# Layer-norm statistics of the later tiles on VectorE, and the D*x term through TensorE, in a selective-scan kernel on eight cores

## The chip, the cores and the metric

The kernel runs on all 8 NeuronCores of one Trainium2 chip as one program; core c works on batch c/2 and on one half of the 4096 channels, and the cores exchange nothing. The metric is the device time in microseconds of the slowest core, the median of several executions. The cores form two dies, 0 to 3 and 4 to 7.

## The reference, cut to what matters

The input x is (4, 2048, 4096) in float32. With N = 16 states, rank 128, 64 experts and the top 8 of them:

```python
xn  = layernorm(x)                       # over the 4096 channels, no scale or bias
xp  = xn @ x_proj_w.T                    # 160 columns: dt_in (128), B (16), C (16)
dt  = softplus(dt_in @ dt_proj_w.T + dt_proj_b)
h_t = exp(dt_t * A) * h_(t-1) + dt_t * B_t * xn_t      # for each channel and each of 16 states
y_t = sum_n h_t[n] * C_t[n] + D * xn_t
p   = softmax(xn @ router_weight + router_bias); w = top 8 of p
out = x + y + xn * sum(w) + (w scattered to 64) @ expert_bias
```

So out = xn * (1/rstd + sum(w) + D) + mean + scan part + expert part, and this is how both kernels put it together: 1/rstd + sum(w) is a number for each time step (called `ws` in the kernel), D one for each channel.

## The kernel before, in words

Each core takes its 2048 time steps in 4 blocks (k) of 512, each block's own 2048 channels in 16 groups of 128 (g runs over the 64 groups of all blocks), and each group's 16 states in 8 pairs (j). One step q of the main loop (512 in all) is one pair of states of one group. The loop is written out by hand; every engine has its own program and they meet at counting semaphores. In a step

- ScalarE makes two decays `exp(dt*A)` of 128x512 (act_exp, L713), after it has copied the last column of step q-2 into the carried state `hst` (L698);
- TensorE makes dt*x*B of the next step in one of two PSUM buffers `be` by matrix products with diagonals (pe_b, L459);
- VectorE scans both states (dve_scan, L848), reading `be` from PSUM;
- GpSimd multiplies by C (pool_c, L935), and TensorE adds the result into `acc` with an identity, two steps later (pe_s, L484).

The rings are short: three buffers for the decays and for the scans, five for the products. Once a group, GpSimd makes u = dt*x (pool_u, L922, at j = 3), TensorE transposes it (L432, j = 4), ScalarE copies it to `uts` (L674, j = 5), and the next group's pe_b reads that. At j = 1 and 2 TensorE and ScalarE make the next dt (L425, L665, L668). At j = 4 ScalarE writes f1 = ws + D for the group (act_f, L684, two 128x256), at j = 6 GpSimd multiplies it by x (pool_f, L942), and VectorE adds `acc` to it for the output (dve_fin, L865, at j = 2 of the next group).

A block needs layer norm, projection and router for its 512 time steps, in four tiles of 128. For block 0 this is done ahead of the loop. For the others the work is laid into the loop of the block before: `slots` gives tile c of the next block at step s of this block (0 to 127) the phase s - 28*c. Phases 0 to 7: one statistics pass each on ScalarE, four sums and four sums of squares over 1024 columns, each an ACTIVATE with an accumulator (act_stats, L542). Phase 8: mean, variance and 1/std from them in seven small ScalarE steps (act_chain). Phases 9 to 12: normalisation in place, 1024 columns each (act_norm, L572). Phases 13 to 22: 32 transposes and 32 projection products on TensorE (L383, L403), copied out by ScalarE (act_ev, phases 14 to 21). Phases 23 to 28: softmax, top 8 and the two small transposes. Ahead of the loop the statistics are made by VectorE already (dve_bn, L788 and L791, eight pieces of 512 columns and a merge), and there act_norm waits for a VectorE step that makes -mean/std (L883). In the last block there are no tiles.

## Time and profile before

Three runs gave 1738.35, 1735.79 and 1735.88 us, median 1735.88. The profiled execution took 1737.91 us. Its slowest core is core 5, with a span of 1736.4 us; the others have 1723.7 to 1731.7.

| core 5 | busy us | share | instructions |
|---|---|---|---|
| TensorE products (PE) | 1377.5 | 79% | 18064 |
| VectorE (DVE) | 1362.4 | 78% | 1305 |
| ScalarE (ACT) | 1232.4 | 71% | 2734 |
| GpSimd (POOL) | 1367.0 | 79% | 648 |

Four engines are about equally busy, and none is full. What each share hides is the stage: there is a stretch ahead of the loop (133 us), three blocks with tiles, and a last block without. DMA engines are busy for about a quarter of the span. The mean TensorE clock granted is 0.957 of full speed.

### The profile page before, as it was taken

To read this page: it belongs to the slowest core of one execution; us is meant where nothing else is said; L and a number is where in the kernel's file an instruction comes from. 1 tells how busy PE (TensorE), PEld (TensorE's weight loads), DVE (VectorE), ACT (ScalarE), POOL (GpSimd) and SP (SyncE) were. 2 spreads that over 40 slices of the span, in tenths; PEclk is the share of its full clock that TensorE was granted. 3 is DMA by queue.
4 is the path that set the end of the run, shared out by engine and by line. 5 is a ranking of instruction groups with operands and counts; after the bars stand their busy time and mean duration, and the time that the engine had idled before them with its cause. 6 is when DMAs were issued, how large, how long until landed. Compare 5 with 4: busy or idle time off the path is not lost.

```text
span 1736.4 us, 49641 instructions; the slowest of 8 cores (1723.7 to 1736.4 us)
## 1 busy us (share of the span) xinstructions
PE 1377.5 (79%) x18064; PEld 954.2 (55%) x18064; DVE 1362.4 (78%) x1305; ACT 1232.4 (71%) x2734; POOL 1367.0 (79%) x648
## 2 busy tenths in 40 slices
PE   1447978788877888878787787978888788888887
PEld 1335656565655565555565565655555566565664
DVE  3437788778788878777878778878878798998997
ACT  2459687777759868687876978768786855655654
POOL 2007878788878879787878888878787899999998
PEclk9669999999999999999999999999999999999999
DMA  8464313122225222213132431312121411111110
GB/s 241 132 169 122 99 32 105 32 77 66 57 77 135 50 81 50 87 36 102 32 106 64 100 92 51 84 47 62 27 56 38 126 39 38 39 38 38 39 39 19
DMA packets 123601, 126.84 MB, mean 73 GB/s; under 512 B 75298, under 2 KB 108706, under 8 KB 120994
## 3 DMA queue, kind: packets, MB, share of 16 engines
q1 hardware_dynamic: 123362, 123.67, 26.2%
q8 instruction: 148, 2.42, 0.6%
q14 instruction: 91, 0.75, 0.2%
HBM read 89.81 MB, written 33.82 MB: 71 GB/s over the span
## 4 chain that ended last, share of the span: by engine, by line
PE 29%; issue 20%; ACT 20%; DVE 15%; POOL 11%; DMA 4%; DVEq 1%; ACTq 1%; SPq 0%; POOLq 0%
DVE ring L848 13%; PE be L459 10%; PE acc L484 9%; ACT ring L713 8%; POOL ring L935 6%; POOL us L922 4%; ACT bd L656 3%; DMA xt_sb<-x 3%; PE scr L383 3%; PE scr L432 2%; PE fpj L403 2%; ACT dump L542 2%; ACT xt_sb L572 1%; ACT dts L665 1%; ACT hst L698 1%
## 5 line engine op out<-in xcount | busy, mean ns | idle before, releaser
L848 DVE TENSOR_TENSOR_SCAN ring<-ring,hst,be 128x512 f32<-128x512 f32 x1024 | 1241.2, 1264 | 291.1 <-ACT ring L713 201.9
L935 POOL TENSOR_TENSOR ring<-ring,crep 128x1024 f32<-128x1024 f32 x512 | 1205.3, 2372 | 245.7 <-DVE ring L848 241.6
L459 PE MATMUL be<-bd,uts 64*128 64x128 f32 x8192 | 615.9, 291 | 116.0 <-DVE ring L848 114.1
L713 ACT ACTIVATE ring<-dts,a_neg 128x512 f32<-128x512 f32 x1024 | 671.7, 710 | 22.5 <-DVE ring L848 22.1
L459 PEld LDWEIGHTS be<-bd,uts 64*128 64x128 f32 x8192 | 521.2, 193 | 275.8 <-issue 275.0
L484 PE MATMUL acc<-ring,idf 64*64 64x256 f32 x8192 | 575.0, 397 | 9.8 <-POOL ring L935 9.7
L484 PEld LDWEIGHTS acc<-ring,idf 64*64 64x64 f32 x8192 | 271.1, 135 | 147.4 <-issue 39.6
L922 POOL TENSOR_TENSOR us<-dts,xnt 128x512 f32<-128x512 f32 x64 | 81.5, 1273 | 86.4 <-DMA xnt<-xns 86.4
L674 ACT ACTIVATE uts<-scr 128x512 f32<-128x512 f32 x64 | 38.1, 596 | 124.5 <-PE scr L432 124.5
L665 ACT ACTIVATE dts<-scr,bvec_sb 128x512 f32<-128x512 f32 x64 | 43.6, 681 | 94.2 <-PE scr L425 94.2
L585 ACT ACTIVATE xn<-scr 128x512 bf16<-128x512 f32 x96 | 57.3, 596 | 74.7 <-PE fpj L403 63.0
L432 PE MATMUL scr<-idf,us 128*128 128x128 f32 x256 | 42.5, 291 | 84.0 <-POOL us L922 84.0
L542 ACT ACTIVATE dump<-xt_sb 128x1024 bf16<-128x1024 f32 x96 | 100.3, 1044 | 0.2
L403 PE MATMUL fpj<-wcat,xn 128*128 128x224 bf16 x512 | 75.2, 272 | 26.5 <-DVE stg L824 18.2
L432 PEld LDWEIGHTS scr<-idf,us 128*128 128x128 f32 x256 | 28.1, 146 | 112.1 <-issue 112.1
L698 ACT ACTIVATE hst<-ring 128x2 f32<-128x2 f32 x384 | 74.6, 194 | 16.3 <-DVE ring L848 15.9
L383 PE MATMUL scr<-idf,xt_sb 128*128 128x128 f32 x384 | 62.3, 285 | 25.5 <-ACT dts L665 14.8
L942 POOL TENSOR_TENSOR f<-f,xnp 128x512 f32<-128x512 f32 x64 | 81.7, 1277 | 0.0
L572 ACT ACTIVATE xt_sb<-xt_sb,mom 128x1024 f32<-128x1024 f32 x64 | 77.5, 1229 | 2.5 <-DVE mom L883 2.5
L383 PEld LDWEIGHTS scr<-idf,xt_sb 128*128 128x128 f32 x384 | 40.2, 140 | 59.1 <-issue 59.1
L403 PEld LDWEIGHTS fpj<-wcat,xn 128*128 128x128 bf16 x512 | 48.6, 101 | 42.4 <-issue 39.4
L383 PE MATMUL be<-idf,xt_sb 128*128 128x128 f32 x128 | 26.8, 356 | 39.6 <-ACT xt_sb L572 39.6
(79 smaller groups left out, 576.7 us busy)
## 6 DMA issues: line engine op xcount, KB each, us to landing
xt_sb<-x SPq DMA_DIRECT2D x16, 2048.0 KB, 8.7
xns<-stg SPq DMA_DIRECT2D x128, 128.0 KB, 2.4
xnt<-xns SPq DMA_DIRECT2D x64, 256.0 KB, 3.4
crep<-bcs SPq DMA_DIRECT2D x32, 512.0 KB, 5.5
xnp<-xns SPq DMA_DIRECT2D x128, 128.0 KB, 3.2
out<-f SPq DMA_DIRECT2D x128, 128.0 KB, 2.5
ring<-wcat SPq DMA_DIRECT2D x1, 3584.0 KB, 20.6
crep<-dtw SPq DMA_DIRECT2D x1, 1024.0 KB, 28.8
```

The source lines that it names most:

```text
L383: ti = T.transpose(out[:, m * 128 : (m + 1) * 128], xt_of(r)[:, (4 * i + m) * 128 : (4 * i + m + 1) * 128], idf[:])
L403: mi = T.matmul(fpj[:, 0:224], half(xn16, i & 1)[:, m * 128 : (m + 1) * 128], wc3[:, dc, :], start=(dc == 0), stop=False, skip_group_check ...
L432: ti = T.transpose(scr[:, c * 128 : (c + 1) * 128], half(us, g & 1)[:, c * 128 : (c + 1) * 128], idf[:])
L459: mi = T.matmul(be[q & 1][:, h * 512 + c * 128 : h * 512 + (c + 1) * 128], half(uts, g & 1)[h * 64 : h * 64 + 64, c * 128 : (c + 1) * 128] ...
L484: mi = T.matmul(acc[h * 64 : h * 64 + 64, ch * 512 : ch * 512 + HT], idf[ch * 64 : ch * 64 + 64, ch * 64 : ch * 64 + 64], half(hC[q % 5], ...
L542: A.activation(dump[:], xt_of(r)[:, m * 1024 : (m + 1) * 1024], AF.Copy if p < 4 else AF.Square, bias=0.0, scale=1.0, accum_out=part[:, (r ...
L572: A.activation(x1, x1, AF.Identity, bias=mo(r, 6), scale=mo(r, 5)).then_inc(a_n, 1)
L698: A.activation(hst[:, dc * N + 2 * j : dc * N + 2 * j + 2], src, AF.Copy, bias=0.0, scale=1.0).then_inc(a_he, 1)
L713: A.activation(half(aE[q % 3], i), half(dts, g & 1), AF.Exp, bias=0.0, scale=a_neg[:, n : n + 1]).then_inc(a_ex, 1)
L848: V.tensor_tensor_scan(out, half(aE[q % 3], i), b, hst[:, n : n + 1], Op.mult, Op.add).then_inc(v_sc, 1)
L922: G.tensor_tensor(half(us, g & 1).rearrange("p (c h t) -> p h c t", c=NTT, h=2), half(dts, g & 1).rearrange("p (h c t) -> p h c t", c=NTT, ...
L935: G.tensor_tensor(hC[q % 5], hE[q % 3], crep[:, j * 1024 : (j + 1) * 1024], Op.mult).then_inc(g_c, 1)
```

## The change

1. The statistics of the later tiles move from ScalarE to VectorE. In phases 0 to 7 VectorE does one piece of 512 columns behind the two scans of the step (dve_bn(r, m)), and in phase 7 the merge. ScalarE has no statistics pass any more.
2. ScalarE's chain (now one for all tiles, also ahead of the loop) starts from VectorE's mean and variance: four small steps in place of seven. In the loop it sits in phase 9, and the normalisation in phases 10 to 13. Ahead of the loop the VectorE step L883 goes.
3. The transposes of a tile wait for the quarter that they read, not for all four (pe_tr).
4. D*x leaves f1: sixteen 128x64 matrices `idd` with D on the diagonal are made once by VectorE ahead of the loop, and at j = 0 of each group TensorE adds four products of 64x256 into `acc` (pe_s). act_f goes; pool_f multiplies x by `ws` straight away, read twice through a stride of zero.
5. The reload of `xnt` (sp_xn) waits also for the products that read it; sp_ws waits for pool_f in place of act_f. The helpers for the kinds of steps go, with code that was never reached.

The core of the diff (renamed waits and deleted unused code left out):

```diff
@@ pe_tr @@
-            if i == 0:
-                T.wait_ge(a_n, 4 * (r + 1))
+            T.wait_ge(a_n, 4 * r + i // 2 + 1)
@@ pe_s, at j == 0 @@
+            T.wait_ge(l_xn[g & 1], 16 * (g // 2 + 1))
+            for ch in (0, 1):
+                for h in (0, 1):
+                    T.matmul(acc[h * 64 : h * 64 + 64, ch * 512 : ch * 512 + HT],
+                             idd[ch * 64 : ch * 64 + 64, dc * 64 : dc * 64 + 64],
+                             half(xnt, g & 1)[ch * 64 : ch * 64 + 64, h * HT : (h + 1) * HT],
+                             start=False, stop=False)
@@ sp_xn @@
             SY.wait_ge(g_u, g - 1)
+            SY.wait_ge(p_s, (g - 2) * NJ + 1)
@@ ScalarE @@
-    def act_stats(r, p):
...
     def act_chain(r):
...
+        A.wait_ge(v_bn0, r + 1)
+        A.activation(mo(r, 4), mo(r, 1), AF.Ln, bias=eps_sb[:, 0:1], scale=1.0).then_inc(a_st, 1)
+        A.activation(mo(r, 3), mo(r, 0), AF.Copy, bias=0.0, scale=-1.0).then_inc(a_st, 1)
+        A.wait_ge(a_st, 3 * r + 1)
         A.activation(mo(r, 5), mo(r, 4), AF.Exp, bias=0.0, scale=-0.5).then_inc(a_st, 1)
-        A.wait_ge(a_st, n0 + 14)
-        A.activation(mo(r, 6), mo(r, 0), AF.Copy, bias=0.0, scale=mo(r, 5)).then_inc(a_e1, 1)
+        A.wait_ge(a_st, 3 * r + 3)
+        A.activation(mo(r, 6), mo(r, 3), AF.Copy, bias=0.0, scale=mo(r, 5)).then_inc(a_e1, 1)
-    def act_f(g):
...
@@ scalar_program, in the loop @@
-            if j == 4:
-                act_f(g)
...
-                if 0 <= ph < 8:
-                    act_stats(r, ph)
-                if ph == 8:
+                if ph == 9:
                     act_chain(r)
-                if 9 <= ph < 13:
-                    act_norm(r, ph - 9)
+                if 10 <= ph < 14:
+                    act_norm(r, ph - 10)
@@ VectorE @@
+    def dve_bn(r, m):
+        if m == 0:
+            V.wait_ge(l_x[r & 1], 16 * (r // 2 + 1))
+            if r:
+                V.wait_ge(v_bn0, r)
+        vi = V.bn_stats(bns[:, m * 6 : m * 6 + 6], xt_of(r)[:, m * 512 : (m + 1) * 512])
+        if m == 7:
+            vi.then_inc(v_st0, 1)
+            V.wait_ge(v_st0, r + 1)
+            V.bn_aggr(mo2(r), bns[:]).then_inc(v_bn0, 1)
@@ vector_program @@
+        V.wait_ge(v_set, 1)
+        V.wait_ge(l_set, 64)
+        for dc in range(NDC):
+            V.tensor_scalar(idd[:, dc * 64 : (dc + 1) * 64], id64[:], dvec[:, dc : dc + 1], None, Op.mult)
...
             for r, ph in slots(q):
+                if 0 <= ph < 8:
+                    dve_bn(r, ph)
@@ pool_f @@
-        G.wait_ge(a_f, g + 1)
+        if g >= 2:
+            G.wait_ge(l_out[g & 1], 32 * (g // 2))
         G.wait_ge(l_xp[g & 1], 32 * (g // 2 + 1))
-        G.tensor_tensor(half(f1, g & 1), half(f1, g & 1), half(xnp, g & 1), Op.mult).then_inc(g_f, 1)
+        G.tensor_tensor(pair(half(f1, g & 1)),
+                        wsb[:, (k & 1) * HT : (k & 1) * HT + HT].unsqueeze(1).to_broadcast([128, 2, HT]),
+                        pair(half(xnp, g & 1)), Op.mult).then_inc(g_f, 1)
```

How the change stands on the engines. ScalarE, kernel before, steps 4 to 6 of the first block (phases 4 to 6 of the first tile): L713 are the decays, L542 the statistics passes, L684 writes f1, L674 copies `uts`, L698 saves the state.

```order
L713 ACTIVATE ring<-dts,a_neg 128x512 x2
L684 ACTIVATE f<-wsb,dvec_sb 128x256 x2
L542 ACTIVATE dump,part<-xt_sb 128x1024
L698 ACTIVATE hst<-ring 128x2
L713 ACTIVATE ring<-dts,a_neg 128x512 x2
L674 ACTIVATE uts<-scr 128x512
L542 ACTIVATE dump,part<-xt_sb 128x1024
L698 ACTIVATE hst<-ring 128x2
```

The same place in the changed kernel: L659 are the decays, L638 copies `uts`, L644 saves the state.

```order
L659 ACTIVATE ring<-dts,a_neg 128x512 x2
L644 ACTIVATE hst<-ring 128x2
L659 ACTIVATE ring<-dts,a_neg 128x512 x2
L638 ACTIVATE uts<-scr 128x512
L644 ACTIVATE hst<-ring 128x2
L659 ACTIVATE ring<-dts,a_neg 128x512 x2
```

The statistics and f1 are gone, so that only decays, the state and the copy are left in these steps.

VectorE, kernel before, from the last steps ahead of the loop to the second output add of the loop (the list calls the scan L848 a SCALAR_TENSOR_TENSOR; L865 is the output add):

```order
L811 SCALAR_TENSOR_TENSOR wdt<-smx 128x1
L812 TENSOR_SCALAR wdt<-e,smx 128x64
L848 SCALAR_TENSOR_TENSOR ring<-ring,hst,be 128x512 x21
L865 TENSOR_TENSOR f<-acc,f 128x512
L848 SCALAR_TENSOR_TENSOR ring<-ring,hst,be 128x512 x16
L865 TENSOR_TENSOR f<-acc,f 128x512
```

The same place in the changed kernel (L787 is the scan, L729 a statistics piece, L733 the merge, L794 the output add; six more pieces stand between in the same manner):

```order
L753 SCALAR_TENSOR_TENSOR wdt<-smx 128x1
L754 TENSOR_SCALAR wdt<-e,smx 128x64
L787 SCALAR_TENSOR_TENSOR ring<-ring,hst,be 128x512 x2
L729 BN_STATS bns<-xt_sb 128x6
...
L787 SCALAR_TENSOR_TENSOR ring<-ring,hst,be 128x512 x2
L729 BN_STATS bns<-xt_sb 128x6
L733 BN_AGGR mom<-bns 128x2
L787 SCALAR_TENSOR_TENSOR ring<-ring,hst,be 128x512 x5
L794 TENSOR_TENSOR f<-acc,f 128x512
```

Behind each of the first eight pairs of scans stands one piece, and the merge behind the eighth.

TensorE, kernel before, around the first products into `acc`: L425 makes dt, L459 makes `be`, L474 is the expert part, L484 adds a product of GpSimd.

```order
L425 MATMUL scr<-xp,dtw 128x512
L459 MATMUL be<-bd,uts 128x128 x8
L474 MATMUL acc<-wd,eb 64x256 x4
L484 MATMUL acc<-ring,idf 64x256 x8
L459 MATMUL be<-bd,uts 128x128 x8
```

The same place in the changed kernel (L414 makes dt, L443 makes `be`, L458 is the expert part, L464 the new products, L472 adds a product of GpSimd):

```order
L414 MATMUL scr<-xp,dtw 128x512
L443 MATMUL be<-bd,uts 128x128 x8
L458 MATMUL acc<-wd,eb 64x256 x4
L464 MATMUL acc<-xnt,idd 64x256 x4
L472 MATMUL acc<-ring,idf 64x256 x8
L443 MATMUL be<-bd,uts 128x128 x8
```

Four products of the shape that L484 has come in ahead of the next `be`.

## Rows read from the trace of the kernel before

**Rows 1.** Groups by line: busy, mean ns of one, idle before.
```profile
L922 POOL TENSOR_TENSOR us<-dts,xnt 128x512 f32<-128x512 f32 x64 | 81.5, 1273 | 86.4 <-DMA xnt<-xns 86.4
...
L684 ACT ACTIVATE f<-wsb,dvec_sb 128x256 f32<-128x256 f32 x128 | 57.3, 495 | 0.0
...
L788 DVE BATCH_NORM_STATS2 bns<-xt_sb 128x6 f32<-128x512 f32 x32 | 19.4, 678 | 27.3 <-DMA xt_sb<-x 27.3
...
L791 DVE BATCH_NORM_AGGREGATE mom<-bns 128x2 f32<-128x48 f32 x4 | 1.5, 371 | 0.4
```
**Rows 2.** Busy time by stretch: the second and the last block.
```profile
551.83:968.53 416.70, 340.40 (x4521) 235.36 (x4518) 333.46 (x300) 324.87 (x753) 339.63 (x161) 0.98 0.27 73
...
1382.98:1725.80 342.82, 301.58 (x4213) 205.78 (x4210) 312.75 (x272) 199.93 (x333) 334.46 (x158) 0.98 0.15 39
```
**Rows 3.** VectorE's waits, 133 to 1383 us: total, times, longest.
```profile
DVE ring L848 <- ACT ring L713: 201.9, 192, 3.8
```
**Rows 4.** Busy time by stretch: phases 0 to 7, first tile; four tiles' sum.
```profile
551.83:575.05 23.22, 17.88 (x259) 12.01 (x255) 19.76 (x18) 21.60 (x46) 19.53 (x9) 1.00 0.28 86
...
sum 96.58, PE 79.11 PEld 54.08 DVE 79.01 ACT 81.61 POOL 81.62; mean PE 19.78 PEld 13.52 DVE 19.75 ACT 20.40 POOL 20.40
```
**Rows 5.** ScalarE in order of time, phases 5 to 8 of that tile.
```profile
567.67 0.60 ACT L674 ACTIVATE uts<-scr 128x512 f32<-128x512 f32 x1 [1.29 <-PE scr L432]
...
570.53 1.04 ACT L542 ACTIVATE dump<-xt_sb 128x1024 bf16<-128x1024 f32 x1
...
571.66 1.32 ACT L713 ACTIVATE ring<-dts,a_neg 128x512 f32<-128x512 f32 x2
```
**Rows 6.** VectorE in order of time, the same tile, then phase 2 of the second.
```profile
557.74 0.67 DVE L865 TENSOR_TENSOR f<-acc,f 128x512 f32<-128x512 f32 x1
558.32 1.27 DVE L848 TENSOR_TENSOR_SCAN ring<-ring,hst,be 128x512 f32<-128x512 f32 x1
...
570.32 7.17 DVE L848 TENSOR_TENSOR_SCAN ring<-ring,hst,be 128x512 f32<-128x512 f32 x6 [1.79 <-ACT ring L713]
...
648.85 3.64 DVE L848 TENSOR_TENSOR_SCAN ring<-ring,hst,be 128x512 f32<-128x512 f32 x3 [3.06 <-ACT ring L713]
```
**Rows 7.** Busy time by stretch: phases 8 to 13, first tile; four tiles' sum.
```profile
575.05:593.41 18.36, 14.10 (x205) 9.80 (x201) 15.29 (x14) 16.70 (x37) 16.96 (x10) 1.00 0.17 45
...
sum 71.33, PE 55.60 PEld 38.75 DVE 59.82 ACT 65.13 POOL 64.80; mean PE 13.90 PEld 9.69 DVE 14.96 ACT 16.28 POOL 16.20
```
**Rows 8.** Busy time by stretch: phases 14 to 22 of the same tile.
```profile
593.41:623.20 29.79, 27.57 (x357) 19.66 (x353) 22.58 (x19) 21.59 (x45) 23.42 (x11) 1.00 0.36 95
```
**Rows 9.** TensorE in order of time, in that stretch.
```profile
609.37 1.09 PE L484 MATMUL acc<-ring,idf 64*64 64x256 f32 x16
610.39 0.66 PE L383 MATMUL scr<-idf,xt_sb 128*128 128x128 f32 x4
```
**Rows 10.** ScalarE in order of time, phases 8 to 10: chain and first normalisation.
```profile
575.24 0.19 ACT L550 ACTIVATE dump<-part 128x4 bf16<-128x4 f32 x1
...
578.70 1.23 ACT L572 ACTIVATE xt_sb<-xt_sb,mom 128x1024 f32<-128x1024 f32 x1
```
**Rows 11.** VectorE in order of time: router steps ahead of the loop, then inside.
```profile
66.69 0.22 DVE L811 SCALAR_TENSOR_TENSOR wdt<-smx 128x1 f32<-128x1 f32 x1
...
628.72 0.20 DVE L798 MAX8 smx<-xpn 128x8 f32<-128x64 f32 x1
...
636.23 2.12 DVE L811 SCALAR_TENSOR_TENSOR wdt<-smx 128x1 f32<-128x1 f32 x1
```
**Rows 12.** GpSimd in order of time, at the last two of these.
```profile
626.98 4.67 POOL L935 TENSOR_TENSOR ring<-ring,crep 128x1024 f32<-128x1024 f32 x2
...
635.96 2.37 POOL L935 TENSOR_TENSOR ring<-ring,crep 128x1024 f32<-128x1024 f32 x1 [1.67 <-DVE ring L848]
```
**Rows 13.** Ahead of the loop: VectorE and ScalarE in order of time.
```profile
56.00 4.84 DVE L788 BATCH_NORM_STATS2 bns<-xt_sb 128x6 f32<-128x512 f32 x8 [9.09 <-DMA xt_sb<-x]
...
100.83 0.60 ACT L585 ACTIVATE xn<-be 128x512 bf16<-128x512 f32 x1 [1.03 <-PE be L383]
```

More of the change, by code:

```diff
@@ L25 @@
 HT = TB // 2
-def kind(q):
-    return TYPES[q % NJ]
-def kinds_before(q, t):
-    return (q // NJ) * TYPES.count(t) + TYPES[: q % NJ].count(t)
 def scratch_order():
@@ L106, in build_program @@
     a_neg = sb("a_neg", [128, NDC * N])
[L107 removed]
+    dvec = sb("dvec_sb", [128, NDC])
+    idd = sb("idd", [128, NDC * 64])
     bvec = sb("bvec_sb", [128, NDC])
@@ L118, in build_program @@
     xt = sb("xt_sb", [128, 2 * D])
-    dump = sb("dump", [128, 1024], BF16)
-    part = sb("part", [128, 2 * 8])
     bns = sb("bns", [128, 8 * 6])
@@ L204, in mo, with mo2 @@
         return mom[:, (r & 3) * 8 + i : (r & 3) * 8 + i + 1]
+    def mo2(r):
+        return mom[:, (r & 3) * 8 : (r & 3) * 8 + 2]
     def diag_of(j, c):
@@ L274, in sp_reload @@
             SY.wait_ge(l_bc[1], 32 * (k + 1))
-        if k and kind(q) == "E":
-            SY.wait_ge(g_c, kinds_before(q + 1, "E"))
-        elif k:
-            SY.wait_ge(v_cd, 2 * kinds_before(q + 1, "Y"))
+        if k:
+            SY.wait_ge(g_c, q + 1)
         SY.dma_start(crep[:, j * 1024 : (j + 1) * 1024],
@@ L842, in dve_scan @@
             if q >= 3:
-                if kind(q - 3) == "E":
-                    V.wait_ge(g_c, kinds_before(q - 2, "E"))
+                V.wait_ge(g_c, q - 2)
                 if (q - 3) // NJ // NDC < NK - 1:
                     V.wait_ge(a_he, q - 2)
-        out = half(hE[q % 3], i) if kind(q) == "E" else b
-        V.tensor_tensor_scan(out, half(aE[q % 3], i), b, hst[:, n : n + 1],
-                             Op.mult, Op.add).then_inc(v_sc, 1)
-    def dve_c(q, i):
-        g, j = divmod(q, NJ)
-        if g % NDC == 0 and i == 0:
-            V.wait_ge(l_c[j], 16 * (g // NDC + 1))
-        if i == 0 and q >= 5:
-            V.wait_ge(p_s, q - 4)
-        V.wait_ge(v_sc, 2 * q + i + 1)
-        V.tensor_tensor(half(hC[q % 5], i), be[q & 1].rearrange("p (t n) -> p n t", n=2)[:, i, :],
-                        crep[:, (2 * j + i) * TB : (2 * j + i + 1) * TB], Op.mult).then_inc(v_cd, 1)
+        V.tensor_tensor_scan(half(hE[q % 3], i), half(aE[q % 3], i),
+                             be[q & 1].rearrange("p (t n) -> p n t", n=2)[:, i, :],
+                             hst[:, n : n + 1], Op.mult, Op.add).then_inc(v_sc, 1)
     def dve_fin(g):
@@ L994 @@
             dvec=np.ascontiguousarray(
-                np.tile(np.asarray(L0_attn_D, np.float32)[sl].reshape(2 * NDC, 64).T, (2, 1))),
+                np.asarray(L0_attn_D, np.float32)[sl].reshape(NDC, 128).T),
             bvec=np.ascontiguousarray(
```

111 lines of the change are left out of this document (23 added, 88 removed).

## The prediction

> **What bounds the kernel now.** I read the busy time by stretch first. It tells two regimes apart. The last block, without tiles, lasts 342.8 us, and GpSimd is busy for 334.5 of them [rows 2]: there the two-input products bind. A block with tiles lasts 416.7 us, with GpSimd at 339.6, TensorE at 340.4, VectorE at 333.5 and ScalarE at 324.9: nobody is full, so the 74 us on top come from engines that take turns. Next, VectorE's waits over the three blocks: 201.9 us in 192 waits were ended by the decays of ScalarE (L713) [rows 3]. Such a wait names who came last, not who was slow; so I cut one block into the phases of its tiles and asked in each what ScalarE itself did.
>
> - Phases 0 to 7 (statistics): 96.6 us for the four tiles, and ScalarE is busy for 81.6 [rows 4]. In order of time its passes and decays lie back to back: decays start at 571.66, the pass before them at 570.53 [rows 5]. ScalarE binds here, but for one wait of 1.29 us for the transposed u.
> - Phases 8 to 13 (chain, normalisation): 71.3 us, ScalarE 65.1 [rows 7]. ScalarE binds here too.
> - Phases 14 to 22 (transposes, projection): 29.8 us in the first tile, TensorE busy for 27.6 and ScalarE for 22.6 [rows 8]. TensorE binds; ScalarE's late decays are an effect, because it waits for transposes.
> - Phases 23 to 27: a chain of small steps through all engines. The change leaves it alone.
>
> **The change part by part.** All times are of core 5 in the profiled execution (span 1736.4 us, 1737.9 with what lies around it; the median of the runs is 1735.9, 2.0 less). I work with differences, and apply them to the median.
>
> *Statistics.* Removed: 96 passes. 570.53 to 571.66 [rows 5] holds one, 1.04 us, its accumulator read and the state copy, less their overlaps; I take 1.13 us for each. Added: 96 pieces and 12 merges on VectorE. A piece takes 678 ns, eight in a row take 4.84 us, so one every 0.60; a merge 0.37 [rows 1, 13], 0.45 with its wait for the pieces. What does VectorE have free? Six scans in a row take 7.17 us, so one every 1.18 and 2.36 for a step [rows 6]. With a piece a step needs 2.96. Eight steps need 23.7, the output add 0.58 (557.74 to 558.32 [rows 6]) and the merge 0.45, together 24.7. The first tile's stretch took 23.2 [rows 4]: it gets 1.5 us longer, since the bound passes from ScalarE to VectorE. The gap for u is no longer on top: behind the scans of j = 3 come GpSimd's product and u (2.4 [rows 12] and 1.3 [rows 1]), transposes (about 0.65), the copy (0.60 [rows 5]) and the first decay with its signal (about 1.0), with the signals between some 6.2 us until the scan of j = 6 may start, and VectorE now needs 0.6 + 2 * 2.96 = 6.5 for what stands between. I find the other three tiles the same way from their scan starts. In the second and fourth, phases 0 to 3 hold a gap for late decays, 3.06 us in the second [rows 6] (the chain of u, and a pass behind it); the pass goes, the pieces fill the rest: no change; phases 4 to 7 get 1.5 longer. The third has a longer gap from the router steps before it and comes out 0.3 shorter. Sum for a block: 1.5 + 1.5 - 0.3 + 1.5 = +4.2 us.
>
> *Chain, normalisation, f1.* The chain had seven steps: from its start at 575.24 to the normalisation at 578.70 are 3.5 us [rows 10], of which the decays (1.32 [rows 5]) take all but 2.1. The new one has four steps, two behind a wait: I take 1.2. Where f1 (495 ns, two per group, 0.8 us together [rows 1]) falls into these phases it goes as well. But ScalarE cannot run ahead to use the time: decays of step q wait for the state copy of step q-2, so for its scans, which leaves a lead of some 1.4 us. In this I take the new chain at 1.2 and a normalisation at 1.13 (1.23 less its overlap [rows 10]). I laid the new ScalarE program out against scans every 2.36: in the first tile, from the start of phase 8 to that of phase 14, it needs 17.1 us where 18.4 were needed [rows 7]; in the second 16.0 for 17.2. The floor by GpSimd is six products of 2.34 (4.67 for two [rows 12]) and one u or f1: 15.3. Four tiles: -5.0 us a block. Outside these phases f1 is on the path once more a block, at its end, where ScalarE makes the next block's diagonals: -0.8. Elsewhere it lies beside waits for TensorE: nothing.
>
> *D*x on TensorE.* Four more products of 64x256 in float32 a group, half of what a step adds with L484: sixteen instructions there take 1.02 us from their start to the next group (609.37 to 610.39 [rows 9]), so 0.51 here, 64 times, 33 us of work. In phases 14 to 22 it is paid in full, and each tile has one j = 0 that falls into them: 4 * 0.51 = +2.1 a block. Elsewhere a step leaves TensorE some 0.6 us or more, and one late `be` is caught up; I count nothing. If that cover were missing everywhere it would be 48 * 0.51 = 24 us in three blocks; in the last block GpSimd covers it with five products in the ring.
>
> *Ahead of the loop.* The sixteen diagonals on VectorE delay the first statistics by about 1 us; the first projection waits for the weights until 32 us anyway. Tiles 1 and 2 hang on the load of x (statistics start when it lands, 9.09 us idle before 56.00 [rows 13]) and the order on VectorE behind it: earlier transposes change nothing. Only in the last tile does ScalarE's first copy wait for transposes, 1.03 us [rows 13]; that goes, the chain costs 0.3 more: -0.7. The first steps of the loop, where ScalarE also makes diagonals, gain 0.9. GpSimd's product with a stride of zero I take at its old price, 1.28 us; the bounds are -0.1 and +0.6 (half again as long), 64 times, so -6 to +38, and the value is that of the nearest row, u, whose operands are read in four dimensions and which takes the same time. The new wait of sp_xn ends some 20 us before its data are used: nothing.
>
> *What the trace doesn't show* is a statistics piece beside a GpSimd product. The nearest rows point both ways. The router's L811, 128x1 with two operands in SBUF, takes 0.22 us ahead of the loop and 2.12 inside, where a GpSimd product started 0.27 us before it [rows 11, 12]: it waits that out. MAX8, with one operand in SBUF, takes 0.20 inside another such product. A piece reads one operand, so I take no wait. Bounds for a piece: 0 and 1.3 us (half a product).
>
> The Trainium skill has the rule behind it (GPSIMD Engine Reference, Key points): GpSimd shares its SBUF interfaces with VectorE and contends with instructions that use both ports or have two SBUF inputs. A statistics piece at 678 ns for 512 columns is no faster than one column a cycle at the clock that the skill gives (VectorE: DVE Perf Modes, Specifications), so by that rule it would not wait and the sum would stay as it is. The trace's L811 agrees with the rule.
>
> *Sum.* A block: +4.2 - 5.0 - 0.8 + 2.1 = +0.5; three blocks +1.5, first steps -0.9, ahead of the loop -0.7, last block 0. Together -0.1 us, which is no change: 1735.9 less 0.1. I take 1735.
>
> **The rivals.**
>
> *A. The relief of ScalarE reaches further* (faster). 201.9 us of VectorE's waiting ended with decays [rows 3], and ScalarE loses 96 * 1.13 + 64 * 0.8 = 160 us. For it: in two of the stretches ScalarE binds, and later stretches start with less delay. Against it: the same stretches get VectorE's 58 us. If a third of the remaining excess of phases 8 to 22 in each block (about 25 us over GpSimd's floor) went too: 3 * 7 = 21 us less, 1714 to 1722.
>
> *B. TensorE is the next bound* (slower). TensorE has 340.4 us of work in a block of 416.7, and gets 8.2 more. If each D*x costs its 0.51 in three blocks, not in a quarter of the groups, that is 18 us more, and the gap for u stays on top of the pieces in half of the twelve statistics stretches, 6 * 0.6: 1757. It decides from the point where TensorE's lead over VectorE is under half a microsecond at j = 2. Against it: in phases 0 to 7 steps get longer, and TensorE gets slack.
>
> *C. The pieces wait for GpSimd as L811 does* (slower). VectorE starts a piece when its scan ends and GpSimd's product waits for the scan's signal, so the piece comes first, but behind u and f1 the product is late and the piece waits 1.3: two in a tile and a little, 2.8 * 12 = 34 us, 1770. By the upper bound, 96 * 1.3 = 125 us.
>
> *D. The change does less than it says*: f1 gone but GpSimd's product longer by its upper bound. In the last block GpSimd is the bound, 16 * 0.6 = 10 us, and some of it in the others: 1750.
>
> **How the numbers follow.** What a measurement can tell from no change is about 0.2%, 3.5 us. Forecast (sum near zero, own range 1727 to 1743): 0.50, of which 0.14 faster, 0.29 same, 0.07 slower, as my hand layout more likely missed a gain of ScalarE's than a loss. A 0.23, faster. B 0.14, C 0.07, D 0.06, slower, with a little of B and D inside 0.2%: 0.02. Together faster 0.37, same 0.31, slower 0.32. The range leaves out the far parts of A, B and C: 1714 to 1757.
>
> **What would show it.** In the profile after: the group of statistics in the loop near 0.68 us each (C: over 1 us); phases 0 to 7 of the four tiles near 100.8 us in place of 96.6, with VectorE near full; phases 8 to 13 near 66.3 in place of 71.3; phases 14 to 22 half a microsecond longer for each tile; the last block at 343 with f1's product at 1.28; the first scan at 132.5 in place of 133.2. VectorE's waits for decays should fall by about 60 us, and that alone must not be taken for a gain, because pieces stand in their place. I am wrong if phases 14 to 27, which I leave alone, move by more than 1 us a tile, or if the pieces wait.

## The result, and the profile after

The changed kernel takes 1757.1 us (median of 4 runs, 1755.3 to 1758.7) against 1735.8 for the kernel before on the same chip: ratio 1.012, 95% interval 1.010 to 1.014. It is slower by 21.3 us; I had forecast no change, 1735, with a range of 1714 to 1757.

The single instructions that I priced cost about what I had taken. These are groups by line of the changed kernel, core 0 (busy, mean ns of one | idle before), the answers to [rows 1]:

```profile
L853 POOL TENSOR_TENSOR us<-dts,xnt 128x512 f32<-128x512 f32 x64 | 81.1, 1268 | 87.7 <-DMA xnt<-xns 87.7
...
L638 ACT ACTIVATE uts<-scr 128x512 f32<-128x512 f32 x64 | 38.3, 598 | 171.2 <-PE scr L421 171.2
...
L729 DVE BATCH_NORM_STATS2 bns<-xt_sb 128x6 f32<-128x512 f32 x128 | 83.6, 672 | 29.1 <-DMA xt_sb<-x 29.1
...
L877 POOL TENSOR_TENSOR f<-wsb,xnp 128x512 f32<-128x512 f32 x64 | 81.5, 1274 | 0.0
```

A statistics piece takes 672 ns in the loop as well, and GpSimd's product with a stride of zero takes 1274 ns, like u. Two rivals are gone with these two rows. What has grown is ScalarE's idle time ahead of the copy of the transposed u, to 171.2 us. The kernel before, core 5:

```profile
L674 ACT ACTIVATE uts<-scr 128x512 f32<-128x512 f32 x64 | 38.1, 596 | 124.5 <-PE scr L432 124.5
```

VectorE's waits for decays in the changed kernel, core 0 (total, times, longest), to be held against [rows 3]:

```profile
DVE ring L787 <- ACT ring L659: 178.9, 139, 14.2
```

The longest of them, 14.2 us, stands ahead of the first scan; the rest is 164.7 us, where the kernel before had 201.9.

Next, the second block by stretch, core 0 (window, length, busy time of each engine, TensorE's granted clock, DMA share, GB/s). The block itself; then phases 0 to 7 of its four tiles as a sum, phases 8 to 13 of the first tile and the sum, and phases 14 to 22 of all four tiles and the sum. They answer [rows 2, 4, 7, 8].

```profile
556.32:979.09 422.77, 350.19 (x4646) 241.31 (x4648) 351.38 (x337) 278.15 (x637) 339.60 (x161) 0.97 0.26 72
...
sum 99.65, PE 81.23 PEld 56.22 DVE 98.14 ACT 56.20 POOL 87.16; mean PE 20.31 PEld 14.06 DVE 24.54 ACT 14.05 POOL 21.79
...
581.27:599.95 18.68, 14.28 (x201) 9.56 (x203) 15.10 (x14) 13.83 (x27) 16.11 (x8) 1.00 0.18 45
...
sum 69.61, PE 56.12 PEld 37.92 DVE 59.09 ACT 53.52 POOL 62.12; mean PE 14.03 PEld 9.48 DVE 14.77 ACT 13.38 POOL 15.53
...
599.95:634.02 34.07, 29.84 (x353) 21.10 (x355) 22.44 (x20) 20.68 (x43) 22.22 (x11) 0.90 0.30 82
692.70:723.24 30.54, 28.66 (x374) 20.49 (x374) 23.23 (x22) 21.77 (x45) 24.64 (x13) 1.00 0.43 103
787.28:818.87 31.59, 28.24 (x349) 20.06 (x349) 22.36 (x20) 20.56 (x43) 21.92 (x11) 0.95 0.29 76
877.68:908.09 30.41, 28.53 (x370) 20.39 (x373) 23.15 (x20) 21.81 (x45) 24.70 (x13) 1.00 0.39 105
sum 126.61, PE 115.27 PEld 82.05 DVE 91.18 ACT 84.81 POOL 93.47; mean PE 28.82 PEld 20.51 DVE 22.79 ACT 21.20 POOL 23.37
```

ScalarE's busy time in the block fell from 324.9 to 278.2 us, and the block got 6 us longer. Phases 14 to 22 show where: the second and fourth tile take 30.5 and 30.4 us, but the first takes 34.1 where it took 29.8 [rows 8], and TensorE's granted clock there is 0.90 on the mean instead of 1.00.

To see which kernel pays where, I cut every profiled execution in the same way from the starts of VectorE's scans, and took means over all eight cores. Each number below but the first column is a mean over the cores. The phases are in us for one block, four tiles added (blocks 0 to 2, block 0 being the first); "14-22, 1+3" is the mean stretch of a first or third tile, "first scan" the time at which the loop starts.

```
kernel                        median   0-7    8-13   14-22   14-22,1+3   first scan
before                        1735.8   96.3   71.4   121.3   30.1        129.8
changed                       1757.1   99.8   69.5   126.5   32.8        132.3
statistics only               1755.0  100.5   69.5   124.6   31.8        130.0
D*x only                      1734.3   96.3   71.2   121.8   30.4        129.9
changed, all four pieces      1748.8   99.9   69.5   124.1   31.6        130.7
changed, xnp later            1729.6   99.7   69.5   118.7   28.9        131.4
changed, 4 staging buffers    1728.0   99.7   69.4   118.6   28.9        129.8
changed, TensorE kept busy    1746.5   99.8   69.5   123.5   31.3        131.7
before, xnp later             1729.3   96.3   71.4   119.8   29.4        129.3
D*x only, xnp later           1729.4   96.3   71.2   120.7   29.9        129.7
before, xnp later, u early    1696.8   92.7   69.3   118.0   28.9        129.1
stats only, both moves        1697.6   99.6   64.4   117.3   28.5        129.9
D*x only, both moves          1689.4   91.2   66.3   120.4   29.7        129.5
changed, both moves           1700.2   99.2   63.5   118.7   28.9        130.7
```

Before to changed, a block: +3.5, -1.9, +5.2, and nothing in phases 23 to 27 (75.9 both) or in the last 16 steps (50.5 and 50.4): +6.8, three times 20.4. The last block gives 1.7 back (342.5 to 340.8), the first scan is 2.5 later: 21.2 us, which is the loss.

**What happens in the first tile.** Here is the second block. ScalarE in order of time in the changed kernel, core 0 (start, us, engine, line, operation, out<-in, count, idle before and what ended it):

```profile
608.88 0.60 ACT L550 ACTIVATE xn<-scr 128x512 bf16<-128x512 f32 x1 [0.69 <-PE fpj L392]
611.90 0.60 ACT L555 ACTIVATE stg<-scr 128x512 f32<-128x512 f32 x1 [2.42 <-DMA xns<-stg]
```

The fourth staging copy waits 2.42 us for a transfer, the spill of the second (there are two staging buffers). SyncE's queue at that time, and GpSimd:

```profile
606.21 1.26 SPq L289 DMA_DIRECT2D xnp<-xns  x2
607.56 5.91 SPq L235 DMA_DIRECT2D xns<-stg  x6
...
604.87 1.27 POOL L877 TENSOR_TENSOR f<-wsb,xnp 128x512 f32<-128x512 f32 x1
```

The second spill (L235) is issued at 607.56. Its staging copy had ended 3.9 us earlier, at 603.7, but in SyncE's program it stands behind the load of xnp, and that load waits until GpSimd has made f (604.87 to 606.14). GpSimd's f hangs on VectorE's scans, and not on ScalarE, so however early ScalarE is, the spill leaves no earlier: 7.6 us after the scan of phase 14 (599.95 here, 593.41 before [rows 8]), before and after the change. TensorE behind it:

```profile
612.64 0.38 PE L414 MATMUL scr<-xp,dtw 128*128 128x512 bf16 x1 [1.74 <-ACT stg L555]
614.53 1.09 PE L372 MATMUL scr<-idf,xt_sb 128*128 128x128 f32 x4 [1.51 <-ACT dts L629]
615.41 0.95 PE L392 MATMUL fpj<-wcat,xn 128*128 128x224 bf16 x4
616.29 2.08 PE L443 MATMUL be<-bd,uts 64*128 64x128 f32 x16
```

And the busy time by stretch behind these waits:

```profile
613.90:620.70 6.80, 6.17 (x48) 4.38 (x52) 4.73 (x5) 3.03 (x6) 2.36 (x1) 0.50 0.29 64
```

TensorE idles 1.74 us, works 0.38, idles 1.51, and then its granted clock is 0.50 for 6.8 us, which is the level of 1.2 GHz: sixteen matmuls of `be` take 2.08 us, against 1.16 at full clock. The same place in the kernel before, core 5: the spills, the fourth staging copy, and TensorE.

```profile
601.05 4.89 SPq L243 DMA_DIRECT2D xns<-stg  x6
...
604.36 0.60 ACT L590 ACTIVATE stg<-scr 128x512 f32<-128x512 f32 x1 [0.43 <-DMA xns<-stg]
...
606.99 0.63 PE L383 MATMUL scr<-idf,xt_sb 128*128 128x128 f32 x4 [1.33 <-ACT dts L665]
```

The copy waited only 0.43 us, TensorE's one wait there was 1.33 us, and the clock stayed.

One tile is not all of them. There are 48 first and third tiles in a profile, six on each of the eight cores. In the kernel before, the fourth copy waited 0.31 to 1.31 us in them, 0.76 on the mean, and TensorE's granted clock fell in 4. In the changed kernel the wait is 1.24 to 3.66 us, 2.31 on the mean, and the clock fell in 41.

### The profile page after: what moved, and what is told of

The parts are those of the page before. It is cut to its first block, busy times and chain, and to the rows that moved or that the text cites. A ratio compares the mean times of both kernels' runs of the same rounds, so it can differ in the third digit from the quotient of the medians.

```text
span 1753.7 us, 50485 instructions; the slowest of 8 cores (1743.7 to 1753.7 us)
## 1 busy us (share of the span) xinstructions
PE 1410.1 (80%) x18576; PEld 976.3 (56%) x18576; DVE 1419.8 (81%) x1425; ACT 1081.0 (62%) x2362; POOL 1366.6 (78%) x648
## 4 chain that ended last, share of the span: by engine, by line
PE 28%; DVE 20%; ACT 19%; issue 18%; POOL 9%; DMA 5%; SPq 1%; DVEq 1%; ACTq 0%; POOLq 0%
DVE ring L787 15%; ACT ring L659 10%; PE be L443 10%; PE acc L472 8%; POOL ring L866 4%; POOL us L853 4%; DMA xt_sb<-x 3%; PE scr L372 2%; ACT xt_sb L537 2%; PE scr L421 2%; PE fpj L392 2%; ACT bd L620 2%; DVE bns L729 2%; DMA xns<-stg 1%; DVE f L794 1%
## 5 line engine op out<-in xcount | busy, mean ns | idle before, releaser
L787 DVE TENSOR_TENSOR_SCAN ring<-ring,hst,be 128x512 f32<-128x512 f32 x1024 | 1242.8, 1263 | 250.5 <-ACT ring L659 178.9
L443 PE MATMUL be<-bd,uts 64*128 64x128 f32 x8192 | 618.1, 292 | 93.3 <-DVE ring L787 89.6
L659 ACT ACTIVATE ring<-dts,a_neg 128x512 f32<-128x512 f32 x1024 | 670.9, 712 | 19.1 <-DVE ring L787 18.9
L443 PEld LDWEIGHTS be<-bd,uts 64*128 64x128 f32 x8192 | 523.2, 194 | 254.5 <-issue 253.7
L472 PE MATMUL acc<-ring,idf 64*64 64x256 f32 x8192 | 572.5, 396 | 7.5 <-POOL ring L866 7.4
L472 PEld LDWEIGHTS acc<-ring,idf 64*64 64x64 f32 x8192 | 277.0, 135 | 140.9 <-issue 22.1
L853 POOL TENSOR_TENSOR us<-dts,xnt 128x512 f32<-128x512 f32 x64 | 81.1, 1268 | 87.7 <-DMA xnt<-xns 87.7
L638 ACT ACTIVATE uts<-scr 128x512 f32<-128x512 f32 x64 | 38.3, 598 | 171.2 <-PE scr L421 171.2
L644 ACT ACTIVATE hst<-ring 128x2 f32<-128x2 f32 x384 | 76.1, 198 | 99.8 <-DVE ring L787 99.7
L729 DVE BATCH_NORM_STATS2 bns<-xt_sb 128x6 f32<-128x512 f32 x128 | 83.6, 672 | 29.1 <-DMA xt_sb<-x 29.1
L877 POOL TENSOR_TENSOR f<-wsb,xnp 128x512 f32<-128x512 f32 x64 | 81.5, 1274 | 0.0
L620 ACT ACTIVATE bd<-id,bnat 128x64 f32<-128x64 f32 x224 | 56.3, 344 | 0.0
```

The lines of the kernel that those rows point to most:

```text
L443: mi = T.matmul(be[q & 1][:, h * 512 + c * 128 : h * 512 + (c + 1) * 128], half(uts, g & 1)[h * 64 : h * 64 + 64, c * 128 : (c + 1) * 128] ...
L472: mi = T.matmul(acc[h * 64 : h * 64 + 64, ch * 512 : ch * 512 + HT], idf[ch * 64 : ch * 64 + 64, ch * 64 : ch * 64 + 64], half(hC[q % 5], ...
L620: ai = A.activation(diag_of(j, c).rearrange("p (t n) -> p n t", n=2)[:, i, :], id64[:], AF.Copy, bias=0.0, scale=bnat[:, col : col + 1])
L659: A.activation(half(aE[q % 3], i), half(dts, g & 1), AF.Exp, bias=0.0, scale=a_neg[:, n : n + 1]).then_inc(a_ex, 1)
L729: vi = V.bn_stats(bns[:, m * 6 : m * 6 + 6], xt_of(r)[:, m * 512 : (m + 1) * 512])
L787: V.tensor_tensor_scan(half(hE[q % 3], i), half(aE[q % 3], i), be[q & 1].rearrange("p (t n) -> p n t", n=2)[:, i, :], hst[:, n : n + 1], O ...
```

## The experiments

**1. Which half of the change.** Two kernels, each with one half. In one the statistics move, with the shorter chain and the earlier transposes, and L684's step stays on ScalarE. The other keeps the statistics on ScalarE and takes D*x to TensorE, by four products a group (the expectation says sixteen, which is the number of matrices).

> This kernel makes the first half of the change alone: the statistics of later tiles on VectorE, with the shorter chain and the transposes that wait for single pieces, while D*x stays in ScalarE's step for f. Theory 1 (ScalarE, relieved, reaches its fourth staging copy before the second spill has landed, TensorE idles behind it and its clock falls in phases 14 to 22 of the first and third tile): the relief of ScalarE in those phases comes from both halves, the statistics one being the larger, so most of the loss is here: 1746 to 1754 us, phases 14 to 22 of the first and third tile 31 to 34 us. Theory 2 (the D matmuls fill TensorE and make it the bound): none of the loss of phases 14 to 22 is here; only the 2.5 us before the first scan stay, and the 5 to 8 us that phases 0 to 13 gave or took: 1733 to 1740 us. My prediction's sum without its D*x term (2.1 us in each block) would give 1729.

> This kernel makes the second half of the change alone: D*x by sixteen narrow matmuls a group step on TensorE, no ScalarE step for f, and the load of the normalized rows that also waits for TensorE; the statistics stay on ScalarE. Theory 1 (staging wait and clock): ScalarE is relieved by 1.03 us a group only, so phases 14 to 22 are longer by no more than the matmuls' 0.5 us a tile plus some of the clock's fall: 1736 to 1744 us. Theory 2 (TensorE filled by the D matmuls, or the load of rows held up by its new wait): the whole loss of phases 14 to 22 is here, 5 us a block and more: 1750 to 1757 us.

Measured: 1755.0 us (ratio 1.0111, 1.0095 to 1.0126) and 1734.3 us (0.9991, 0.9982 to 0.9999). The whole loss comes with the statistics alone, a little over the range that I had given for it; D*x on TensorE costs nothing on its own (1.7 us under the range that I had given), and 2.1 us on top of the statistics (1755.0 to 1757.1). The clock fell in 33 of the 48 tiles with the statistics alone (mean wait of the fourth copy 2.07 us), and in 1 with D*x alone (0.58). So it is not TensorE's 33 us of new matmuls, although the price of 1757 that I had put on that rival happens to be the measured one. This is the kernel with the statistics alone, core 6, the first tile of the second block in phases 14 to 22, without any D matmul in it:

```profile
595.79:629.90 34.11, 28.82 (x344) 20.68 (x347) 22.43 (x19) 21.45 (x45) 22.19 (x11) 0.90 0.32 82
```

The same 34.1 us, and the same clock of 0.90.

**2. The spill ahead of the load, and more staging buffers.** Two ways to take the wait away, in the changed kernel. The first moves one load in SyncE's program:

```diff
-            if j == 1 and g + 1 < NG:
-                sp_xp(g + 1)
             ...
             for r, ph in slots(q):
                 ...
+            if j == 3 and g + 1 < NG:
+                sp_xp(g + 1)
```

The second leaves SyncE alone and gives each of a tile's four staging copies a buffer of its own:

```diff
-    stg = sb("stg", [128, 2 * TB])
+    stg = sb("stg", [128, 4 * TB])
...
-            u = (4 * r + i) // 2
-            if u:
-                A.wait_ge(l_sp[i & 1], 32 * u)
-            ai = A.activation(half(stg, i & 1), src[:], AF.Copy, bias=0.0, scale=1.0)
+            if r:
+                A.wait_ge(l_sp[i & 1], 64 * r)
+            ai = A.activation(half(stg, i), src[:], AF.Copy, bias=0.0, scale=1.0)
```

> The changed kernel with one move in SyncE's order: the load of xnp for the next group is issued at the end of step 3 of a group, behind the spills of steps 0 to 3, instead of ahead of step 1's spill. Nothing else is changed. Theory 1 (the second spill stands in SyncE's queue behind that load, which waits for GpSimd's f; ScalarE's fourth staging copy waits for the spill, TensorE idles 1.7 and 1.5 us and its clock falls): the second spill is issued 3 to 4 us earlier, the fourth staging copy waits for nothing, phases 14 to 22 of the first and third tile go from 31 to 34 us back to 29.5 to 30.5, six tiles, so 9 to 18 us less: 1739 to 1748 us. Rival (TensorE is simply full there and its clock falls by itself): within 3 us of the changed kernel, 1754 to 1760.

> The changed kernel with its own order on SyncE, but four staging buffers instead of two, so that a staging copy waits only for the spills of the tile before. The second spill still stands behind the load of xnp. Theory 1 (it is the staging copy's wait for the second spill, and TensorE's idling behind it, that costs): the same gain as by the move of the load, 1727 to 1733 us, phases 14 to 22 of the first and third tile at 28.9 to 29.5 us. Rival (the transfers collide, a late spill itself or the load beside it slows something else): phases 14 to 22 stay at 31 us or more and the time over 1745.

Measured: 1729.6 us (0.9959, 0.9947 to 0.9972) and 1728.0 us (0.9962, 0.9948 to 0.9976), so 27.5 and 29.1 us less than the changed kernel, and below the kernel before. Both were to come out equal if it is the wait that costs, and they do. With four buffers the spill still leaves late, 7.6 us after the scan of phase 14 (592.62 on core 1), so a late transfer does no harm by itself:

```profile
598.88 1.27 SPq L289 DMA_DIRECT2D xnp<-xns  x2
600.24 3.93 SPq L235 DMA_DIRECT2D xns<-stg  x6
```

The gain is larger than the 9 to 18 us that I expected of the move, as every one of the six tiles goes to the same 28.9: 7.8 us a block, 23.4 in all. Most of the rest is in the last 16 steps of the blocks (50.4 to 49.7) and ahead of the loop (132.3 to 131.4). SyncE's queue with the load moved (core 2), and the busy time of the first tile's stretch:

```profile
594.78 9.65 SPq L235 DMA_DIRECT2D xns<-stg  x8
604.53 1.26 SPq L289 DMA_DIRECT2D xnp<-xns  x2
```

```profile
593.44:622.33 28.89, 26.93 (x353) 19.31 (x355) 22.44 (x19) 20.65 (x43) 22.27 (x11) 1.00 0.36 95
```

All eight issues of spills stand together, the load behind them, and the clock is 1.00, as in all 48 tiles of this kernel.

**3. The same move in the other kernels.**

> The kernel before the change, with the load of xnp issued at the end of step 3 instead of ahead of step 1's spill, and nothing else. There ScalarE reached the fourth staging copy only 0.43 us before the spill had landed. Theory 1 (what was lost is the lead that ScalarE won, turned into a wait for the spill and half clock): little stands to be won here, 0 to 0.8 us in each of six tiles, 1731 to 1736 us. Rival (the place of that load costs much in any kernel, and the change only happened to be measured with it): as much as in the changed kernel, 1707 to 1716 us.

> Statistics on ScalarE, D*x on TensorE, and the load of xnp behind the spills. If the statistics on VectorE bring something once the spill is out of the way, this is slower than the changed kernel with the same move (1729.6 us): its phases 8 to 13 are 71.4 instead of 69.5 us a block and phases 14 to 22 of the first and third tile 30 instead of 28.9, against 96.3 instead of 99.8 in phases 0 to 7: 1726 to 1733 us, so the same within 3 us. Rival (ScalarE's relief is worth more than VectorE's load): 1736 or more.

Measured: 1729.3 us (0.9966, 0.9954 to 0.9978) and 1729.4 us (0.9966, 0.9953 to 0.9979). The kernel before gains 5.7 us on the runs beside it (1735.0), 1.7 us beyond the fast end of my expectation, which I had built on the 0.43 us of one tile where the mean is 0.76. It is still only a fifth of what the changed kernel gains: the loss was made by ScalarE's lead running into a fixed time. And with that wait gone, three kernels stand within 0.4 us: neither half of the change is worth anything yet. The relief of ScalarE, an estimated 160 us of work, must still go into some wait.

**4. The wait or the clock.** The changed kernel, its wait kept, with needless matmuls on TensorE ahead of its two idle stretches in phase 17:

```diff
+    def pe_warm(n):
+        for _ in range(n):
+            T.matmul(fpj[:, 256:384], idf[:], idf[:], start=False, stop=False,
+                     skip_group_check=True)
...
             if j == 1 and g + 1 < NG:
+                if any(ph == 17 for r, ph in slots(q)):
+                    pe_warm(7)
                 pe_dt(g + 1)
...
+                if ph == 17 and j == 1:
+                    pe_warm(7)
                 if 13 <= ph < 21:
                     pe_tr(r, ph - 13)
```

> The changed kernel as it is, SyncE's order too, with seven needless 128x128 matmuls on TensorE ahead of its wait for the staging copy in phase 17 of the first and third tile, and seven more ahead of the transposes behind it; they write columns that nothing reads. The wait of the fourth staging copy for the second spill (2.4 us in one tile) stays. Theory 1a (the wait costs mostly by what it does to TensorE's clock: 6.8 us at half clock behind it): the clock stays at full, phases 14 to 22 of those tiles go from 32.8 to 29.5 to 30.5 us, six tiles: 1739 to 1748 us. Theory 1b (the wait itself is the price, the clock a by-product): phases 14 to 22 stay at 32 us or more and the time is 1754 to 1764 us, the needless matmuls' own time added.

Measured: 1746.5 us (1.0067, 1.0050 to 1.0084), 10.6 less than without them. The time is in the range of 1a, the stretch (31.3) between the two, and the clock fell in none of the 48 tiles. The first seven needless matmuls (a float32 one counts as two) and the wait that is still there, then the stretch's length and clock (core 3):

```profile
608.15 1.83 PE L413 MATMUL fpj<-idf 128*128 128x128 f32 x14
...
608.86 0.60 ACT L564 ACTIVATE stg<-scr 128x512 f32<-128x512 f32 x1 [2.06 <-DMA xns<-stg]
```

```profile
597.27:628.20 30.93, 29.95 (x381) 22.56 (x383) 22.43 (x19) 20.69 (x43) 22.24 (x11) 1.00 0.31 78
```

The wait is 2.06 us, the clock 1.00, the stretch 30.93: 2.0 over the 28.9 without the wait. The changed kernel has one tile that shows the same without any padding, the third of block 0. Its wait and TensorE's two idle stretches, and then the whole:

```profile
377.06 0.60 ACT L555 ACTIVATE stg<-scr 128x512 f32<-128x512 f32 x1 [2.16 <-DMA xns<-stg]
...
377.80 0.38 PE L414 MATMUL scr<-xp,dtw 128*128 128x512 bf16 x1 [1.48 <-ACT stg L555]
379.69 0.52 PE L372 MATMUL scr<-idf,xt_sb 128*128 128x128 f32 x3 [1.51 <-ACT dts L629]
```

```profile
365.36:396.33 30.97, 26.99 (x353) 19.32 (x355) 22.44 (x19) 20.69 (x43) 22.21 (x11) 1.00 0.33 89
```

TensorE idled 1.48 and 1.51 us, nearly as long as in the other tile, but the clock stayed at 1.00 and the stretch took 30.97. So in these tiles a wait of 2.1 to 2.2 us costs 2.0 to 2.1, and the clock, where it falls, up to 3.1 more (34.07 less 30.97). Over all tiles the stretch goes from 28.9 without the wait to 31.3 with it and to 32.8 with the clock's fall as well: 2.4 us for the wait and 1.5 for the clock. The times say the same, 16.9 us (1729.6 to 1746.5) and 10.6 (1746.5 to 1757.1). Both theories hold a part, and the wait's is the larger. The Trainium skill (TensorE: Matmul & The Clock Gate, Part 1) says that an idle array is clocked at half the rate of a busy one. The granted clock of 0.50 here, and the 2.08 us for `be` against 1.16, agree.

**5. All four pieces first.** The changed kernel with the old rule for transposes, which wait until the tile's four pieces are normalized (`if i == 0: T.wait_ge(a_n, 4 * (r + 1))`).

> The changed kernel, but a tile's transposes wait until all four pieces of it are normalized, as in the kernel before, ahead of the loop and in it. Theory (ahead of the loop the early transposes make TensorE run in small pieces with idle time, at half clock, and bring a tile's spills into the load of the next x): the first scan starts 1 to 3 us earlier, near 130 instead of 132.3 us, and the blocks gain or lose less than 1 us each: 1753 to 1757 us. Rival (the early transposes ahead of the loop are a gain and the lateness comes from VectorE's statistics and sixteen small operations at the start): the first scan starts 1 to 4 us later, 1758 to 1762 us. If the early transposes in the loop are what puts ScalarE ahead of the spill, the phases 14 to 22 also go back toward 30 us in the first and third tile, and it is 1742 to 1750 us.

Measured: 1748.8 us (1.0070, 1.0058 to 1.0083), 8.4 less than the changed kernel. It is under the first range and inside the last one; the first scan is 1.6 us earlier, and phases 14 to 22 of the first and third tile go to 31.6, a part of the way to 30. The fourth copy waits 1.77 us on the mean in place of 2.31, and the clock fell in 27 of the 48 tiles in place of 41. So the earlier transposes are a loss here and not a gain, and in the loop it comes through the same wait.

**6. Where the relief is lost: u.** Phases 8 to 13 of the first and third tile did not get shorter (18.5 to 18.7 us). They end behind step 5 of a group, where ScalarE waits for the transposed u. The changed kernel with the load moved, and u issued one step earlier on GpSimd:

```diff
-            if j == 3 and g + 1 < NG:
+            if j == 2 and g + 1 < NG:
                 pool_u(g + 1)
```

> The changed kernel with the load of xnp moved, and in addition GpSimd's u of the next group issued behind the products of step 2 instead of step 3. Theory (phases 8 to 13 of the first and third tile did not become shorter, 18.7 us, since step 5 of a group waits for u, which stood behind the products of step 3, which wait for its scans; whatever ScalarE wins ahead of that is lost there): ScalarE's wait for the transposed u, 1.9 us in phase 13, goes, phases 8 to 13 of those tiles fall by 0.8 to 1.9 us, and so do many groups of all blocks: 1680 to 1715 us. Rival (step 5 is long because ScalarE is full, or GpSimd's 1.27 us only moves from one place of its row to another): within 5 us of 1729.6.

Measured: 1700.2 us (0.9799, 0.9787 to 0.9812). ScalarE's copy of the transposed u in phase 13 of the first tile, second block, in the kernel before, then in the changed kernel:

```profile
591.81 0.60 ACT L674 ACTIVATE uts<-scr 128x512 f32<-128x512 f32 x1 [1.11 <-PE scr L432]
```

```profile
597.20 0.60 ACT L638 ACTIVATE uts<-scr 128x512 f32<-128x512 f32 x1 [1.89 <-PE scr L421]
```

With both moves, the copy and GpSimd (L853 makes u):

```profile
581.57 0.60 ACT L638 ACTIVATE uts<-scr 128x512 f32<-128x512 f32 x1 [0.30 <-PE scr L421]
...
577.43 1.27 POOL L853 TENSOR_TENSOR us<-dts,xnt 128x512 f32<-128x512 f32 x1
578.65 7.28 POOL L866 TENSOR_TENSOR ring<-ring,crep 128x1024 f32<-128x1024 f32 x3
```

And ScalarE's waits for it over the whole kernel with both moves (total, times, longest):

```profile
ACT uts L638 <- PE scr L421: 104.2, 61, 3.8
```

The wait falls from 1.89 to 0.30 us there and from 171.2 to 104.2 in all. The kernel before had 1.11 at this place: what ScalarE won ahead of it, it waited. GpSimd loses nothing by it, since u now fills a gap in which it waited for scans. The last block, which has no spills, goes from 341.0 to 333.9 by this move alone.

**7. The change once more, with both waits out of the way.** Both moves in each of the four kernels, to read what each half is worth.

> The kernel before the change, with the load of xnp behind the spills and GpSimd's u behind the products of step 2. Theory 2 (two sync points, the spill and u, take what ScalarE is relieved of; without them ScalarE's work counts): here ScalarE is the busiest of the four kernels with both moves, so this is clearly slower than the changed kernel with both moves (1700.2): 1706 to 1718 us. Rival (the statistics and D*x are worth nothing even with both sync points gone, VectorE's and TensorE's new load eats the relief): 1697 to 1704 us.

> Both moves, D*x on TensorE, statistics on ScalarE. Theory 2: between the two, 1701 to 1710 us: one step of 1.03 us in each group is off ScalarE, no statistics are. Rival (the statistics on VectorE cost more in phases 0 to 7 than they free later, +3.5 against -1.9 us a block): faster than the changed kernel with both moves, 1693 to 1698 us.

> Both moves, statistics on VectorE, D*x by ScalarE's step for f. Theory 2: the D*x part is worth what its 1.03 us of ScalarE stands on the path in some of 64 groups: 1702 to 1712 us against 1700.2 with it. Rival (D*x on TensorE is worth nothing, its matmuls take what ScalarE's step gives): 1697 to 1702 us.

Measured: 1696.8 us for the kernel before with both moves (0.9773, 0.9761 to 0.9786), 1689.4 with D*x alone (0.9726, 0.9712 to 0.9740), 1697.6 with the statistics alone (0.9804, 0.9769 to 0.9839), 1700.2 with both. Theory 2, that ScalarE's work counts once both sync points are gone, missed in all three, and falls as I put it: the kernel with the fullest ScalarE is not the slowest. D*x alone is also 3.6 us faster than the rival had it. D*x on TensorE is worth 7.5 us on the kernel before with both moves; the statistics on VectorE gain nothing there that can be told (the interval of that kernel is wide, some 6 us either way), and cost 10.8 us on top of D*x. So the change as a whole still brings nothing, 1700.2 to 1696.8. Phases 0 to 7 tell why. The four tiles' sum with both moves, the changed kernel (core 1), then D*x only (core 3):

```profile
sum 100.25, PE 84.77 PEld 58.54 DVE 98.14 ACT 56.51 POOL 85.90; mean PE 21.19 PEld 14.64 DVE 24.53 ACT 14.13 POOL 21.47
```

```profile
sum 92.89, PE 81.73 PEld 55.73 DVE 78.98 ACT 80.45 POOL 81.56; mean PE 20.43 PEld 13.93 DVE 19.74 ACT 20.11 POOL 20.39
```

With the statistics VectorE is busy for 98.1 of 100.3 us, which is a bound of its own that no reordering of the others lifts; without them the stretch takes 92.9 us and no engine is busy for more than 81.7. By the table, the statistics cost 6.9 us a block in phases 0 to 7 (92.7 to 99.6) and give back 4.9 in phases 8 to 13. On top of D*x they cost 8.0 and give back 2.8 there and 1.7 in phases 14 to 22. D*x has already shortened phases 0 to 13 (91.2 and 66.3 against 92.7 and 69.3), probably by the same ScalarE time; no run separates that.

The kernel with D*x on TensorE, statistics on ScalarE and both moves beats both kernels of this case: 1689.4 us, 2.7% less than before.

## Why the prediction was wrong

- *Phases 0 to 7, +4.2 a block:* measured +3.5 (96.3 to 99.8). VectorE is the bound, as I had laid out, at 98.1 busy of 99.7. The mechanism is right; with the statistics alone it is +4.2 (100.5).
- *Phases 8 to 13, -5.0:* measured -1.9. This is a step that failed. In the second and fourth tile my layout held (17.2 to about 16.0), in the first and third there was no gain (18.5 to 18.7): the stretch ends behind ScalarE's wait for u, which GpSimd issues behind a product that waits for scans. I had written that chain out for phases 0 to 7 and not for phase 13. With u one step earlier the statistics give 4.9 in these phases (69.3 to 64.4) and the whole change 5.8 (69.3 to 63.5), near my number.
- *Phases 14 to 22, +2.1, nothing but D's matmuls:* measured +5.2. This is the step that made the loss: it missed by 3.1 us a block, as the one before did, but with its wait taken away the changed kernel is as fast as the kernel before with the same move (1729.6 and 1729.3). I read "TensorE binds" [rows 8] and took ScalarE's time there for free; I never looked at SyncE's queue, though the staging wait of 0.43 us ahead of the fourth copy was in the trace of before. The prediction has no term for it. ScalarE already came there 0.43 us too early, and in that tile the change brought it there some 2 us earlier still. Without that wait the changed kernel has 118.7, less than the 121.3 of before, or the 119.8 of before with the same move. The +2.1 for the matmuls themselves is near: +2.4 with both moves (118.0 to 120.4), +1.4 on top of the statistics (117.3 to 118.7), and +0.5 to +0.9 while waits covered them.
- *Block end, f1's -0.8:* 50.5 before and 50.4 after for the last 16 steps; nothing. *Last block, 0:* -1.7.
- *Ahead of the loop, -0.7:* measured +2.5 in the mean first scan. Not settled: three other kernels with the same instructions ahead of the loop had 130.7 to 131.7, those with the statistics alone 129.9 and 130.0, and those with the statistics' old ones 129.1 to 129.9. The loss is some 1 to 2.5 us, and its cause wasn't tried beyond experiment 5.
- *VectorE's waits for decays:* down by 37 us inside the loop, from 201.9 [rows 3] to 164.7, where I said 60. Where the missing part went is open. The two waits above don't account for it: with both moves, the kernel before and the changed one stand at 163.6 and 136.4 us inside the loop (core 3 of each), only 27 apart.
- *The rivals:* C (pieces wait for GpSimd) and D (a dearer product) are refuted by the 672 and 1274 ns. The Trainium skill's rule (GPSIMD Engine Reference, Key points), that GpSimd's shared interfaces hurt instructions with two SBUF inputs, agrees with a one-input piece that waits for nothing. B (TensorE the next bound) gave 1757. D*x alone at 1734.3, and 2.1 us more for it on top of the statistics where B takes 18 beyond the sum, refute it; the number agrees by chance. A (the relief reaches further) did not come even with both moves: of its 21 us they leave 7.5 for D*x and none for the statistics, and the whole change is then 3.4 us slower than the kernel before (1700.2 to 1696.8). The true mechanism was none of the four: work won by one engine ran into a transfer that hangs on another.

I had named the sign for this, phases 14 to 27 moving by more than 1 us a tile: the first and third tile moved by 2.7.

## What to carry to other kernels

Before an engine is relieved, follow its program to the next places where it waits, for transfers too, and ask what releases each. Where the trace shows even a wait of 0.4 us, the engine already comes too early. All that is won ahead of such a place is waited there, or worse, it idles TensorE into half clock. In a queue that serves many consumers (SyncE's here) a transfer that waits for a slow engine holds up all that stand behind it; moving one such load by two steps was worth 27 us in the changed kernel (5.7 in the kernel before), and one product's place on GpSimd another 29. The some 160 us of work that the change took off ScalarE were worth nothing without these moves, and with them only D*x's part paid, 7.5 us. And where work moves to another engine, the gain ends when that engine is full, as VectorE is in phases 0 to 7.
